# Relative logits of an attention kernel: shifted by two predicated copies with a ScalarE copy between them, in place of a masked product and a reduction

## The chip, the core and the metric

The kernel runs on one core of one Trainium2 chip. The metric is the device time of one execution in microseconds, lower is better. Three executions of the kernel before are known; their median is 3522.76 us.

## The reference

The input is an image batch x of 2 x 128 x 256 x 256. Two layers are applied, each `x = x + f(_gn(x))`. The first f is halo attention on windows of 8 x 8 queries and 12 x 12 keys with 4 heads of 32 channels; the second f is a 3 x 3 convolution on 128 channels. The change touches the logits of the attention:

```python
q = q * SCALE
attn = jnp.einsum('bnd,bmd->bnm', q, k)
attn = attn + rel_pos_emb(q, rel_height, rel_width) + FIXED_MASK
attn = jax.nn.softmax(attn, axis=-1)
out = jnp.einsum('bnm,bmd->bnd', attn, v)
```

`rel_pos_emb` takes, for each query, the products of q with a table of relative positions and shifts each query's row of products by the position of that query in its window (`rel_to_abs`), once for the width and once for the height. `FIXED_MASK` is minus infinity on all but one position in four, so the kernel splits image and windows by parity: 4 parities (PAR), each with 4 x 4 queries (QS = 4) and 6 x 6 keys (KS = 6, KN = 36). For one axis there are then RN = 9 products for each query, of which a query uses 6 that follow one another, starting at 0, 1, 2 or 3 by the query's place.

## The kernel before

After the weights and the first image's statistics, the attention stage runs over 128 **units** (a strip of 8 rows, left or right half; 64 units for each image). Each unit has four **groups**, numbered n over all units; g = 0 to 3 is the group's place in its unit. A group is 8 pairs of a window row and a parity row (PAIRS = 8) on 128 partitions (queries of two parities, 4 heads, 16 queries each). The loop is written out in full: each engine's program goes through the units u and, in each, through g; what stands in one pass of it is called a **step** here. In a step each engine works on several groups at once, the younger ones at an earlier state: `on(n - 1, GT)` stands for the group before this one. Each engine runs its instructions strictly in the order written, and semaphores (`wait_ge`, `then_inc`) tie the engines together.

In one step, in this order:

- TensorE (PE): scores of group n with the 18 relative products behind each 36 scores into `ps_s[g % 2]` (L595; it waits for `s2_done` of the group two before, which frees that buffer), values (L605), output (L622, which needs `pt1_done`), transposes (L548), the projections of q and k for a later unit (L532, L537), output projection (L637).
- VectorE (DVE): the sum over the masked products `brel` of group n-1 (L668), the sums of the exponentials of group n-2 (L672, waits for `exp_done`), the copy of the relative products of group n out of PSUM (L677), reciprocals (L683), the residual sum (L692, waits for `y_mm`), scores plus relative logits of group n-1 (L699, gives `s2_done`), row maxima (L705, gives `max_done`), in one step of each unit two `bn_stats` (L718), the masked copy of q (L726), in the steps g = 1 and 2 a maximum or minimum over the tile (L733), and in units 0 to 59 further `bn_stats` for the second image's moments in the step g = 3 (L742).
- ScalarE (ACT): values out of PSUM (`vf`, L775), output out of PSUM (`of`, L780), first half of the transposed probabilities (`pt`, L787), k (`kf`, L764), second half of `pt` (L792), the exponential of group n-1 (L796, waits for `sub_done`), in the steps g = 3 and g = 0 the normalisation of half a unit's rows (`own_rows`, L840), and the cast of z to half precision (`high`, L851).
- GpSimd (POOL): the sum of the two axes' relative logits of group n-1 (`erel`, L868), the normalised probabilities of group n-2 (`d`, L875), the masked products `prod` of group n (L884, two instructions), the subtraction of the maximum from the scores of group n-1 (L891, waits for `max_done`, gives `sub_done`), and the low part of z (L900, L902).

The shift of the relative logits is thus done by arithmetic: POOL multiplies the four candidates of each of the 6 keys with a 0/1 mask `shift`, and DVE adds the four. A third stage after the attention (L972 to L1117) is the convolution.

Of the kernel before, what the change touches and what calls it, by code (L numbers as in the profile page):

```python
# [5 lines left out]
F32 = mybir.dt.float32  # L6
# [80 lines left out]
def conv_preact_program(nc, x_in, wqkv_in, wout_in, rel_in, wconv_in, bias_in, ident_in, gsum_in,  # L87
                        shift_in, edge_in, own_head_in, x1_dram, out):
    with ExitStack() as ctx:
# [9 lines left out]
        gsum = sb("gsum", 128, F32)  # L99
        shift = sb("shift", 2 * QS, F32)  # L100
        own_head = sb("own_head", HEADS, F32)
# [175 lines left out]
        with ExitStack() as pa:  # L277
# [16 lines left out]
            with nc.Block() as block:  # L294
                @block.sync
                def _(sp):
                    sp.dma_start(raw[:, 0:3 * C], wqkv_in).then_inc(w_loaded, 16)
                    sp.dma_start(raw[:, 3 * C:3 * C + 2 * RN], rel_in).then_inc(w_loaded, 16)
                    sp.dma_start(raw[:, SPANS[1][0]:SPANS[1][1]], wout_in).then_inc(w_loaded, 16)
                    sp.dma_start(raw[:, SPANS[2][0]:SPANS[2][1]], wconv_in).then_inc(w_loaded, 16)  # L300
                    sp.dma_start(bias[:], bias_in).then_inc(w_loaded, 16)
                    sp.dma_start(ident[:], ident_in).then_inc(w_loaded, 16)
                    sp.dma_start(gsum[:], gsum_in).then_inc(w_loaded, 16)
                    sp.dma_start(shift[:], shift_in).then_inc(w_loaded, 16)
                    sp.dma_start(edge[:], edge_in).then_inc(w_loaded, 16)
                    sp.dma_start(own_head[:], own_head_in).then_inc(w_loaded, 16)

                    def load(row, r):
                        sp.dma_start(abuf[:, r * A_ROWS * W:(r + 1) * A_ROWS * W],
                                     x_in[:, bass.ds(row, A_ROWS), :]  # L310
                                     .rearrange("p a b -> p (a b)")).then_inc(x_loaded[r], 16)
                    for r in range(A_RING):
                        load(r * A_ROWS + PAD, r)
                    with sp.bass.Fori(0, A_TILES // A_RING - 1, engines=[sp.engine], hint_back_edge=True) as i:
                        for r in range(A_RING):
                            row = sp.snap((i * A_RING + (A_RING + r)) * A_ROWS + PAD)
                            sp.wait_ge(x_used, i * A_RING + r + 1)
                            load(row, r)
                    for r in range(2):
                        sp.dma_start(view(xb, 0, 128, r * ZR * LC, [[LC, ZR], [1, LC]]),  # L320
                                     x_in[:, 0:ZR, (UW - PAD) * r:(UW - PAD) * r + LC]).then_inc(first_loaded[r], 16)
# [67 lines left out]
        with ExitStack() as pb:  # L389
            names = ("zf_done", "zh_done", "zl_done", "q_mm", "k_mm", "kf_done", "qb_done", "s_mm", "rel_out", "prod_done",  # L390
                     "b_done", "e_done", "s2_done", "max_done", "sub_done", "exp_done", "sum_done", "rcp_done",
# [14 lines left out]
            NS = PAIRS * KN  # L406
            rel = sb("rel", 2 * PAIRS * 2 * RN, F32, pb)
            prod = sb("prod", 2 * PAIRS * KS * QS, F32, pb)
            brel = sb("brel", 2 * PAIRS * KS, F32, pb)
            erel = sb("erel", NS, F32, pb)  # L410
# [114 lines left out]
            def _(pe):  # L525
# [114 lines left out]
                units(pe, body)  # L640

            @block.vector
            def _(dve):
# [12 lines left out]
                def body(u, s, slot, on):  # L656
                    h = slot % 2
                    for g in range(GROUPS):
# [5 lines left out]
                        by_pair = lambda t, b: view(t, 0, 128, b * NS, [[KN, PAIRS], [1, KN]])  # L664
                        if on(n - 1, GT):

                            dve.wait_ge(sem["prod_done"], n)
                            dve.tensor_reduce(brel[:], view(prod, 0, 128, 0, [[QS, 2 * PAIRS * KS], [1, QS]]),  # L668
                                              AX.X, ALU.add).then_inc(sem["b_done"], 1)
                        if on(n - 2, GT):  # L670
# [3 lines left out]
                        if on(n, GT):  # L674
                            dve.wait_ge(sem["s_mm"], n + 1)
                            need(dve, sem["prod_done"], n - 1)
                            dve.tensor_copy(view(rel, 0, 128, b0 * PAIRS * 2 * RN, [[2 * RN, PAIRS], [1, 2 * RN]]),  # L677
                                            view(ps_s[g % 2], 0, 128, KN, [[KR, PAIRS], [1, 2 * RN]])
                                            ).then_inc(sem["rel_out"], 1)
                        if on(n - 2, GT):  # L680
# [3 lines left out]
                        if on(u - 2 if g else u - 3, UNITS):  # L684

                            xu, xp, xh = (u - 2, g - 1, h) if g else (u - 3, PAR - 1, 1 - h)
                            if xp == 0:
# [6 lines left out]
                                                     oscale[:, 0:1], view(x1, 0, 128, off, dims), ALU.mult, ALU.add  # L694
                                                     ).then_inc(sem["x1_done"], 1)
                        if on(n - 1, GT):
                            dve.wait_ge(sem["e_done"], n)
# [59 lines left out]
            def _(act):  # L757
# [9 lines left out]
                def body(u, s, slot, on):  # L767
                    h = slot % 2
                    for g in range(GROUPS):
# [6 lines left out]
                        if on(n - 4, GT):  # L776
# [5 lines left out]
                                     view(ps_o, 0, 128, 0, [[GW * QN, PAR], [1, GW * QN]])  # L782
                                     ).then_inc(sem["of_done"], 1)
                        if on(n - 3, GT):
                            act.wait_ge(sem["t_mm"], n - 2)
# [72 lines left out]
            def _(pool):  # L858
                def body(u, s, slot, on):
                    h = slot % 2  # L860
                    for g in range(GROUPS):
                        n = u * GROUPS + g
                        b0, b1 = g % 2, 1 - g % 2
                        if on(n - 1, GT):
# [3 lines left out]
                            pool.tensor_tensor(view(erel, 0, 128, 0, [[KN, PAIRS], [KS, KS], [1, KS]]),  # L868
                                               view(brel, 0, 128, 0, [[KS, PAIRS], [0, KS], [1, KS]]),
                                               view(brel, 0, 128, PAIRS * KS, [[KS, PAIRS], [1, KS], [0, KS]]),  # L870
                                               ALU.add).then_inc(sem["e_done"], 1)
                        if on(n - 2, GT):
# [5 lines left out]
                                               ).then_inc(sem["norm_done"], 1)  # L878
                        if on(n, GT):
                            pool.wait_ge(sem["rel_out"], n + 1)  # L880
                            need(pool, sem["b_done"], n)
                            for ax in range(2):

                                last = pool.tensor_tensor(  # L884
                                    view(prod, 0, 128, ax * PAIRS * KS * QS, [[KS * QS, PAIRS], [QS, KS], [1, QS]]),
                                    view(rel, 0, 128, b0 * PAIRS * 2 * RN + ax * RN, [[2 * RN, PAIRS], [1, KS], [1, QS]]),
                                    view(shift, 0, 128, ax * QS, [[0, PAIRS], [0, KS], [1, QS]]), ALU.mult)
                            last.then_inc(sem["prod_done"], 1)
                        if on(n - 1, GT):
# [274 lines left out]
```

## Time and profile before

| what | us |
|---|---|
| median of 3 executions | 3522.76 |
| lowest and highest | 3522.46, 3523.82 |
| the profiled execution | 3521.84 |
| its span, from first to last instruction | 3520.1 |

The attention stage lies between about 111 us (first L726) and 2442 us (end of the last L726) of the span. Busy shares over the whole span: PE 93%, DVE 94%, ACT 80%, POOL 75%. TensorE's granted clock is 1.00 in both stretches that the windows below compare. A busy share is an average; the order of the instructions of one unit, and who waits for whom, is read from the timeline.

### The profile page before, as it was taken

The numbers are of one execution on the slowest core, as the hardware profiler recorded it, in microseconds if no ns is written. First come the engines' busy times: TensorE is split into PE (matmuls) and PEld (weight loads), VectorE is DVE, ScalarE is ACT, GpSimd is POOL, SyncE is SP. The second block draws the span as 40 slices with busy tenths as digits, with TensorE's granted clock in tenths as the row PEclk, the third lists the DMA queues.
The fourth block names the chain that finished last, engine by engine and source line by source line (L and its number), as shares of the span: only waits on it lengthen the run. The fifth ranks groups of instructions, "written<-read, shape, count | busy, mean of one in ns | idle before, by whom it ended". The sixth has DMA issues, their size and how long they took to land. (4 is left out here: it accounts for less than half of the span.)

```text
span 3520.1 us, 135736 instructions
## 1 busy us (share of the span) xinstructions
PE 3280.4 (93%) x55822; PEld 2222.0 (63%) x55822; DVE 3314.1 (94%) x5655; ACT 2810.3 (80%) x4951; POOL 2643.7 (75%) x3839
## 2 busy tenths in 40 slices
PE   0699999999999999899999999999699999999999
PEld 0477777777777777677777777777244444444444
DVE  9799999999999999999999999999799888888887
ACT  0788888888888889799999999998667777777774
POOL 1688888888888878788888888888556665656664
PEclk9999999999999999999999999999799999999999
DMA  9334433443344333233333333332433443434332
GB/s 401 105 108 120 123 117 108 120 123 117 107 121 123 111 87 93 75 93 93 93 93 93 93 93 93 93 92 71 161 135 147 154 156 148 150 150 158 150 147 86
DMA packets 433702, 431.58 MB, mean 123 GB/s; under 512 B 10176, under 2 KB 406336, under 8 KB 414656
## 3 DMA queue, kind: packets, MB, share of 16 engines
q1 hardware_dynamic: 433088, 422.91, 37.3%
q8 instruction: 444, 7.27, 0.9%
q14 instruction: 170, 1.39, 0.1%
HBM read 288.39 MB, written 134.48 MB: 120 GB/s over the span
## 5 line engine op out<-in xcount | busy, mean ns | idle before, releaser
L1117 POOL TENSOR_TENSOR sb_tf<-sb_cf 128x1024 f32<-128x1024 f32 x256 | 610.1, 2384 | 416.0 <-DVE sb_tl L1098 386.7
L595 PEld LDWEIGHTS ps_s<-sb_kf,sb_qb 128*64 128x64 f32 x16384 | 523.5, 138 | 186.0 <-issue 111.0
L726 DVE TENSOR_TENSOR sb_qb<-ps_q,sb_own_head 128x1024 f32<-128x1024 f32 x512 | 621.0, 1213 | 10.5 <-PE ps_q L532 10.1
L1003 PE MATMUL ps_c<-sb_th,sb_wc_h 128*128 128x512 f16 x1536 | 586.2, 382 | 23.6 <-DVE sb_tl L1098 23.6
L595 PE MATMUL ps_s<-sb_kf,sb_qb 128*64 128x54 f32 x16384 | 592.0, 225 | 14.2 <-issue 9.0
L868 POOL TENSOR_TENSOR sb_erel<-sb_brel 128x288 f32<-128x288 f32 x512 | 351.3, 686 | 315.3 <-DVE sb_brel L668 272.9
L1003 PE MATMUL ps_c<-sb_th,sb_wc_l 128*128 128x512 f16 x1536 | 585.3, 381 | 0.0
L1003 PE MATMUL ps_c<-sb_tl,sb_wc_h 128*128 128x512 f16 x1536 | 585.1, 381 | 0.0
L884 POOL TENSOR_TENSOR sb_prod<-sb_rel,sb_shift 128x192 f32<-128x192 f32 x1024 | 502.8, 512 | 1.4 <-DVE sb_rel L677 1.4
L1032 ACT CAST sb_th<-sb_tf 128x1024 f16<-128x1024 f32 x256 | 263.9, 1043 | 274.5 <-POOL sb_tf L1117 273.4
L1098 DVE TENSOR_TENSOR sb_tl<-sb_tf,sb_th 128x1024 f16<-128x1024 f32 x256 | 424.6, 1659 | 17.1 <-ACT sb_th L1032 17.1
L605 PE MATMUL ps_v<-sb_wq_h,sb_zz 128*64 128x128 f16 (+1 forms) x8192 | 434.0, 220 | 1.9 <-issue 1.7
L902 POOL TENSOR_TENSOR sb_zz<-sb_zf,sb_zz 128x264 f16<-128x264 f32 (+1 forms) x512 | 376.3, 735 | 78.6 <-ACT sb_zz L851 78.6
L1088 DVE SCALAR_TENSOR_TENSOR sb_oc<-ps_c,sb_wscale,sb_oc 128x1024 f32<-128x1024 f32 x256 | 322.5, 1280 | 80.7 <-PE ps_c L1003 80.4
L796 ACT ACTIVATE sb_scores<-sb_scores,sb_alpha 128x288 f32<-128x288 f32 x512 | 274.4, 536 | 154.4 <-POOL sb_scores L891 143.9
L764 ACT COPY sb_kf<-ps_k 128x576 f32<-128x576 f32 x512 | 331.0, 646 | 72.2 <-PE ps_k L537 71.5
L637 PE MATMUL ps_y<-sb_of,sb_wo 128*128 128x256 f32 x1024 | 335.7, 410 | 45.9 <-DVE sb_x L692 33.7
L605 PE MATMUL ps_v<-sb_wq_l,sb_zz 128*64 128x128 f16 (+1 forms) x4096 | 376.0, 220 | 0.3 <-issue 0.3
L605 PEld LDWEIGHTS ps_v<-sb_wq_h,sb_zz 128*64 128x64 f16 (+1 forms) x8192 | 372.5, 110 | 5.0 <-issue 4.5
L1024 ACT ACTIVATE sb_cf<-sb_xc,sb_dtab,sb_ctab 128x32 f32<-128x32 f32 (+2 forms) x768 | 357.3, 552 | 17.8 <-DMA sb_xc<-x 17.8
L622 PE MATMUL ps_o<-sb_pt,sb_vf 124*32 124x64 f32 x16384 | 336.6, 222 | 24.9 <-ACT sb_pt L792 24.5
L875 POOL TENSOR_TENSOR sb_d<-sb_scores,sb_srcp 128x288 f32<-128x288 f32 x512 | 342.5, 669 | 10.3 <-DVE sb_srcp L683 6.9
(131 smaller groups left out, 7564.4 us busy)
## 6 DMA issues: line engine op xcount, KB each, us to landing
sb_xc<-x SPq DMA_DIRECT2D x64, 1280.0 KB, 5.4
sb_x<-rows SPq DMA_DIRECT2D x128, 512.0 KB, 4.0
x<-sb_x SPq DMA_DIRECT2D x128, 512.0 KB, 3.8
out<-sb_oc SPq DMA_DIRECT2D x64, 1024.0 KB, 3.9
sb_xb<-rows SPq DMA_DIRECT2D x124, 520.0 KB, 5.9
sb_abuf<-rows SPq DMA_DIRECT2D x16, 2048.0 KB, 12.3
sb_st<-rows SPq DMA_DIRECT2D x64, 512.0 KB, 5.1
sb_xb<-rows SPq DMA_DIRECT2D x4, 780.0 KB, 11.0
```

Of the source, the lines that this page charges most:

```text
L595: last = pe.matmul(s_at, qb[:, qc:qc + QB], kf[:, kc:kc + KR], start=True, stop=True)
L605: last = pe.matmul(ps_v[hi * HK:hi * HK + keys, p * C:(p + 1) * C], z_at(z, vslot, p, GW * WK * vg + hi * HSTEP, [[1, keys]]), w[:, 2 * C: ...
L622: last = pe.matmul(o_at, v_at, p_at, start=True, stop=True)
L726: dve.tensor_tensor(view(qb, 0, 128, vh * QBW + p * NW * QB, [[QB, NW], [QN, HEADS], [1, QN]]), view(ps_q, 0, 128, 0, [[QN, NW], [0, HEADS ...
L868: pool.tensor_tensor(view(erel, 0, 128, 0, [[KN, PAIRS], [KS, KS], [1, KS]]), view(brel, 0, 128, 0, [[KS, PAIRS], [0, KS], [1, KS]]), view ...
L875: pool.tensor_tensor(view(d, 0, 128, b0 * DB, [[HK, 4], [DLO, 2], [1, KN]]), view(sp_, 0, 128, b0 * NS, [[KN, PAIRS], [1, KN]]), view(srcp ...
L884: last = pool.tensor_tensor(view(prod, 0, 128, ax * PAIRS * KS * QS, [[KS * QS, PAIRS], [QS, KS], [1, QS]]), view(rel, 0, 128, b0 * PAIRS ...
L902: pool.tensor_tensor(z_at(zl, vslot, p, first, dims), view(zf, 0, 128, (vslot % 2) * PAR * PLANE + p * PLANE + first, dims), z_at(zh, vslo ...
L1003: last = pe.matmul(m_at, wt[:, tap], t_at(z), start=(c == 0), stop=(c == 8))
L1024: last = act.activation(view(cf, 0, 128, c0 + off, dims), view(xc, 0, 128, r + off, dims), ACT.Identity, bias=dtab[:, col], scale=ctab[:, ...
L1098: dve.tensor_tensor(view(tl, 0, 128, at, [[CW, PAIRROWS], [1, W]]), view(tf, 0, 128, k * TF, [[W, PAIRROWS], [1, W]]), view(th, 0, 128, at ...
L1117: pool.tensor_tensor(tf[:, k * TF:(k + 1) * TF], view(cf, 0, 128, c0 + ra * W, [[2 * W, PAIRROWS], [1, W]]), view(cf, 0, 128, c0 + rb * W, ...
```

## The change

The masked products and their sum go. A query's shift is 0 to 3 columns, two bits; the table `turn` holds both bits for both axes as integers. DVE copies, where the upper bit is set, the products from two columns on over the first 7 columns, in place in PSUM (`by_two`). ACT then copies the first 6 columns out of PSUM into `brel` (`rel_out`), in its step between `of` and the first `pt`. DVE copies, where the lower bit is set, the 6 columns from one column on out of PSUM over that (`b_done`), in its step between the residual sum and the scores. `brel` has two buffers now, `rel` and `prod` are gone, and POOL's `erel` reads `brel` of group n-1 from its buffer. The diff below is cut; its loop parts come in the order VectorE, ScalarE, GpSimd, then the tables on the host.

```diff
-            rel = sb("rel", 2 * PAIRS * 2 * RN, F32, pb)
-            prod = sb("prod", 2 * PAIRS * KS * QS, F32, pb)
-            brel = sb("brel", 2 * PAIRS * KS, F32, pb)
+            brel = sb("brel", 2 * 2 * PAIRS * KS, F32, pb)
...
+            def rel_at(g, step, cols):
+                return view(ps_s[g % 2], 0, 128, KN + step, [[KR, PAIRS], [RN, 2], [1, cols]])
+            def turned_by(bit, cols):
+                return view(turn, 0, 128, 2 * bit, [[0, PAIRS], [1, 2], [0, cols]])
+            def brel_at(b):
+                return view(brel, 0, 128, b * 2 * PAIRS * KS, [[2 * KS, PAIRS], [KS, 2], [1, KS]])
...
-                        if on(n - 1, GT):
-                            dve.wait_ge(sem["prod_done"], n)
-                            dve.tensor_reduce(brel[:], view(prod, 0, 128, 0, [[QS, 2 * PAIRS * KS], [1, QS]]),
-                                              AX.X, ALU.add).then_inc(sem["b_done"], 1)
...
                         if on(n, GT):
                             dve.wait_ge(sem["s_mm"], n + 1)
-                            need(dve, sem["prod_done"], n - 1)
-                            dve.tensor_copy(view(rel, 0, 128, b0 * PAIRS * 2 * RN, [[2 * RN, PAIRS], [1, 2 * RN]]),
-                                            view(ps_s[g % 2], 0, 128, KN, [[KR, PAIRS], [1, 2 * RN]])
-                                            ).then_inc(sem["rel_out"], 1)
+                            dve.copy_predicated(rel_at(g, 0, KS + 1), turned_by(0, KS + 1), rel_at(g, 2, KS + 1)
+                                                ).then_inc(sem["by_two"], 1)
...
+                        if on(n, GT):
+                            dve.wait_ge(sem["rel_out"], n + 1)
+                            dve.copy_predicated(brel_at(b0), turned_by(1, KS), rel_at(g, 1, KS)
+                                                ).then_inc(sem["b_done"], 1)
...
+                        if on(n, GT):
+                            act.wait_ge(sem["by_two"], n + 1)
+                            need(act, sem["e_done"], n - 1)
+                            act.copy(brel_at(b0), rel_at(g, 0, KS)).then_inc(sem["rel_out"], 1)
...
-                        if on(n, GT):
-                            pool.wait_ge(sem["rel_out"], n + 1)
-                            need(pool, sem["b_done"], n)
-                            for ax in range(2):
-                                last = pool.tensor_tensor(
-                                    view(prod, 0, 128, ax * PAIRS * KS * QS, [[KS * QS, PAIRS], [QS, KS], [1, QS]]),
-                                    view(rel, 0, 128, b0 * PAIRS * 2 * RN + ax * RN, [[2 * RN, PAIRS], [1, KS], [1, QS]]),
-                                    view(shift, 0, 128, ax * QS, [[0, PAIRS], [0, KS], [1, QS]]), ALU.mult)
-                            last.then_inc(sem["prod_done"], 1)
...
-    shift = np.concatenate([(QS - 1 - part[:, None] % QS == np.arange(QS)),
-                            (QS - 1 - (part[:, None] // QS) % QS == np.arange(QS))], axis=1).astype(np.float32)
+    steps = np.stack([QS - 1 - part % QS, QS - 1 - part // QS % QS], axis=1)
+    turn = np.concatenate([steps // 2, steps % 2], axis=1).astype(np.uint32)
```

## Rows read from the trace of the kernel before

**Rows 1.** First line of the profile's page: the span of the profiled execution.

```profile
span 3520.1 us, 135736 instructions
```

**Rows 2.** Busy time by stretch: PE, PEld, DVE, ACT, POOL; clock; DMA share; GB/s.

```profile
400.00:1150.00 750.00, 729.44 (x16196) 554.15 (x16192) 744.34 (x1539) 652.27 (x1215) 641.66 (x1134) 1.00 0.39 116
1600.00:2400.00 800.00, 781.85 (x18095) 625.79 (x18095) 788.00 (x1624) 728.22 (x1360) 711.70 (x1265) 1.00 0.34 92
```

**Rows 3.** DVE timeline (start, us, what): `bn_stats` of step g = 0, distant units.

```profile
416.93 1.28 DVE L718 BATCH_NORM_STATS2 sb_stats<-sb_x 128x6 f32<-128x512 f32 x2
...
1232.16 1.28 DVE L718 BATCH_NORM_STATS2 sb_stats<-sb_x 128x6 f32<-128x512 f32 x2
...
1612.81 1.28 DVE L718 BATCH_NORM_STATS2 sb_stats<-sb_x 128x6 f32<-128x512 f32 x2
...
2427.57 0.68 DVE L718 BATCH_NORM_STATS2 sb_stats<-sb_x 128x6 f32<-128x512 f32 x1
```

**Rows 4.** DVE timeline, second image, a whole step g = 1 and its end.

```profile
2022.57 0.54 DVE L668 TENSOR_REDUCE sb_brel<-sb_prod 128x96 f32<-128x384 f32 x1
2023.03 0.44 DVE L672 TENSOR_REDUCE sb_ssum<-sb_scores 128x8 f32<-128x288 f32 x1
2023.39 0.30 DVE L677 COPY sb_rel<-ps_s 128x144 f32<-128x144 f32 x1
2023.60 0.19 DVE L683 RECIPROCAL sb_srcp<-sb_ssum 128x8 f32<-128x8 f32 x1
2023.71 0.43 DVE L692 SCALAR_TENSOR_TENSOR sb_x<-ps_y,sb_oscale,sb_x 128x256 f32<-128x256 f32 x1
2024.06 0.45 DVE L699 TENSOR_TENSOR sb_scores<-ps_s,sb_erel 128x288 f32<-128x288 f32 x1
2024.54 0.45 DVE L705 TENSOR_REDUCE sb_smax<-sb_scores 128x8 f32<-128x288 f32 x1
2024.91 1.21 DVE L726 TENSOR_TENSOR sb_qb<-ps_q,sb_own_head 128x1024 f32<-128x1024 f32 x1
2026.04 1.21 DVE L733 TENSOR_REDUCE sb_tmax<-sb_x 128x4 f32<-128x1024 f32 x1
2027.17 0.54 DVE L668 TENSOR_REDUCE sb_brel<-sb_prod 128x96 f32<-128x384 f32 x1
```

**Rows 5.** ACT timeline of the same unit: own rows, then a step's chain.

```profile
2018.14 1.33 ACT L840 ACTIVATE sb_zf<-sb_xb,sb_shift_t,sb_rstd_t 128x520 f32<-128x520 f32 x1
2019.36 0.43 ACT L851 CAST sb_zz<-sb_zf 128x264 f16<-128x264 f32 x1
...
2022.32 0.54 ACT L796 ACTIVATE sb_scores<-sb_scores,sb_alpha 128x288 f32<-128x288 f32 x1
2022.76 1.33 ACT L840 ACTIVATE sb_zf<-sb_xb,sb_shift_t,sb_rstd_t 128x520 f32<-128x520 f32 x1
2024.17 0.42 ACT L851 CAST sb_zz<-sb_zf 128x264 f16<-128x264 f32 x1
2024.62 0.58 ACT L775 COPY sb_vf<-ps_v 124x512 f32<-124x512 f32 x1
2025.11 0.38 ACT L780 COPY sb_of<-ps_o 128x256 f32<-128x256 f32 x1
2025.37 0.59 ACT L787 COPY sb_pt<-ps_t 64x512 f32<-64x512 f32 x1
...
2027.12 0.54 ACT L796 ACTIVATE sb_scores<-sb_scores,sb_alpha 128x288 f32<-128x288 f32 x1
```

**Rows 6.** POOL timeline, the step after: idle before in brackets, with its releaser.

```profile
2027.79 0.69 POOL L868 TENSOR_TENSOR sb_erel<-sb_brel 128x288 f32<-128x288 f32 x1 [0.64 <-DVE sb_brel L668]
2029.17 0.98 POOL L884 TENSOR_TENSOR sb_prod<-sb_rel,sb_shift 128x192 f32<-128x192 f32 x2
2030.11 0.67 POOL L891 TENSOR_TENSOR sb_scores<-sb_scores,sb_smax 128x288 f32<-128x288 f32 x1
```

**Rows 7.** ACT timeline of that step: the exponential and what it waited for.

```profile
2030.82 0.54 ACT L796 ACTIVATE sb_scores<-sb_scores,sb_alpha 128x288 f32<-128x288 f32 x1 [0.23 <-POOL sb_scores L891]
```

More of the change, by code:

```diff
@@ L87, in conv_preact_program @@
 def conv_preact_program(nc, x_in, wqkv_in, wout_in, rel_in, wconv_in, bias_in, ident_in, gsum_in,
-                        shift_in, edge_in, own_head_in, x1_dram, out):
+                        turn_in, edge_in, own_head_in, x1_dram, out):
     with ExitStack() as ctx:
@@ L99, in conv_preact_program @@
         gsum = sb("gsum", 128, F32)
-        shift = sb("shift", 2 * QS, F32)
+        turn = sb("turn", 4, U32)
         own_head = sb("own_head", HEADS, F32)
@@ L303, in _ @@
                     sp.dma_start(gsum[:], gsum_in).then_inc(w_loaded, 16)
-                    sp.dma_start(shift[:], shift_in).then_inc(w_loaded, 16)
+                    sp.dma_start(turn[:], turn_in).then_inc(w_loaded, 16)
                     sp.dma_start(edge[:], edge_in).then_inc(w_loaded, 16)
@@ L389, in conv_preact_program @@
         with ExitStack() as pb:
-            names = ("zf_done", "zh_done", "zl_done", "q_mm", "k_mm", "kf_done", "qb_done", "s_mm", "rel_out", "prod_done",
+            names = ("zf_done", "zh_done", "zl_done", "q_mm", "k_mm", "kf_done", "qb_done", "s_mm", "rel_out", "by_two",
                      "b_done", "e_done", "s2_done", "max_done", "sub_done", "exp_done", "sum_done", "rcp_done",
@@ L868, in body @@
                             pool.tensor_tensor(view(erel, 0, 128, 0, [[KN, PAIRS], [KS, KS], [1, KS]]),
-                                               view(brel, 0, 128, 0, [[KS, PAIRS], [0, KS], [1, KS]]),
-                                               view(brel, 0, 128, PAIRS * KS, [[KS, PAIRS], [1, KS], [0, KS]]),
+                                               view(brel, 0, 128, b1 * 2 * PAIRS * KS, [[2 * KS, PAIRS], [0, KS], [1, KS]]),
+                                               view(brel, 0, 128, b1 * 2 * PAIRS * KS + KS,
+                                                    [[2 * KS, PAIRS], [1, KS], [0, KS]]),
                                                ALU.add).then_inc(sem["e_done"], 1)
@@ L1153 @@
         "groups": groups,
-        "shift": shift,
+        "turn": turn,
         "edge": np.concatenate([first, final], axis=1).astype(np.float32),
```

## The prediction

> **What bounds the kernel now.** I read the page's first line, then the busy times of one stretch per image, then the starts of one instruction that comes once in a unit, and last the timelines of one unit. The span is 3520.1 us [rows 1]; the profiled execution took 3521.84, 1.7 us more, and stands 0.9 us under the median of 3522.76, so a change of the span is added to the median as it is. Only the attention stage is touched. In it DVE is busy 99.2% of the stretch in the first image and 98.5% in the second, PE 97.3% and 97.7%, ACT 87% and 91%, POOL 86% and 89% [rows 2]. The bound is DVE in the first image, and DVE with PE close behind in the second. A unit takes (1232.16 - 416.93) / 44 = 18.53 us in the first image and (2427.57 - 1612.81) / 46 = 17.71 us in the second [rows 3]; the first pays for the second image's moments (L742). Of the 128 units I count 57 of the long kind and 66 of the short kind as steady, and leave out five that fill the pipeline or lie in the disturbed spot around 1240 us.
>
> The busy shares don't say in what order the engines wait for each other. That is in the timelines. DVE's step is a dense row of instructions, each starting a little before the one in front ends [rows 4]. ACT's steps are uneven: at g = 3 and g = 0 the own rows (L840) push everything behind them back by 2019.36 - 2018.14 = 1.22 us and 2024.17 - 2022.76 = 1.41 us [rows 5]. Today DVE hardly feels that: between ACT's exponential (which DVE's sums need in the next step) and the next exponential, DVE needs nothing of ACT.
>
> **The parts.** From DVE go the reduction (0.46 us from its start to the next start) and the copy L677 (0.21), in every group [rows 4]. Predicated copies are in no row. The nearest rows are the copy of 144 elements (0.30) and the scores of 288, which read PSUM and SBUF (0.45): 0.15 / 144 = 1.04 ns an element and 0.15 us fixed. That gives 0.27 us for the first copy (112 elements) and 0.25 for the second (96); overlapping the next instruction by 0.09 as L677 does, they hold DVE for 0.18 and 0.17. Cheap end: the 8-element reciprocal, which holds DVE for 0.11 [rows 4]. Dear end: a second pass over the elements, 0.12 and 0.10 more. I take the middle, as both operand kinds are in those rows. So DVE's own load falls by 0.67 - 0.35 = 0.32 us a group, 1.28 a unit: to 0.985 x 17.71 - 1.28 = 16.16, and in the first image to 0.992 x 18.53 - 1.28 = 17.10.
>
> The Trainium skill, "VectorE: DVE Perf Modes", section on the TRN2 errata, prices a copy out of PSUM at 120 cycles of 0.96 GHz plus one per element. By an estimate from it the two copies take 0.24 and 0.23 us, and the sum below would come to 18.67 us a unit and about 3594 us; for L677 it gives 0.275 where the row has 0.30, so the row decides.
>
> ACT gains a copy of 96 elements. Its copies of 256 take 0.38 and of 512 about 0.58 [rows 5], 0.8 ns an element: 0.25 us, with 0.18 (no elements) as the cheap end. POOL loses its two products, 0.98 us a group [rows 6]; POOL sets no pace, but the subtraction (L891) no longer queues behind them and can start as soon as the maximum is there. The DMA of the table stays one DMA; nothing is moved on any queue but ACT's and DVE's.
>
> **The new waits are the larger part.** ACT's copy of group n comes behind `vf` and `of` in its queue, hence behind the own rows, the cast and the exponential of the step before. DVE's second predicated copy waits for it; behind that wait stand the scores, the maximum, `bn_stats`, q and tile instructions, so PE (`s2_done`), POOL and ACT's own next exponential wait too. That closes a ring: second copy, scores, maximum, subtraction, exponential, own rows, cast, `vf`, `of`, ACT's copy, second copy of the next group. I sum it from start of the second copy to the next one's start:
>
> - Second copy to exponential: 0.17 + 0.48 (L699 to L705) + 0.45 (L705) [rows 4], 0.08 to POOL (L668's end 2027.71 to 2027.79), 0.67 (L891) [rows 4, 6], 0.04 to ACT (2030.78 to 2030.82) [rows 6, 7]: 1.89 us. ACT's own way from its copy to the exponential is shorter: 0.25 + 1.89 + 0.03 = 2.17 around, against about 0.22 + (2027.12 - 2025.37 = 1.75) = 1.97 through its queue [rows 5].
> - From g = 3 to g = 0: exponential to own rows 0.44, own rows 1.22, cast 0.45, `vf` 0.49, `of` 0.26 [rows 5]: 2.86; with ACT's copy 0.25 and 0.03 to DVE, 1.89 + 2.86 + 0.28 = 5.03.
> - From g = 0 to g = 1: the same with 1.41 in place of 1.22: 3.05; 1.89 + 3.05 + 0.28 = 5.22.
> - From g = 1 to g = 2 and from g = 2 to g = 3 there are no own rows, and the ring takes 1.89 + 0.44 + 0.45 + 0.49 + 0.26 + 0.28 = 3.81. DVE's own row is longer: 0.17 + 0.48 + 0.37 + 1.13 + 1.13 + 0.36 (sums) + 0.18 (first copy) + 0.11 + 0.35 = 4.28 [rows 4], so DVE decides, twice 4.28.
>
> A unit takes 5.03 + 5.22 + 8.56 = 18.81 us, in either image, as the extra `bn_stats` at g = 3 now lie in DVE's wait. That is 0.28 more than 18.53 and 1.10 more than 17.71: 57 x 0.28 + 66 x 1.10 = 16 + 73 = 89 us. The saving on DVE is real, and turns into idle time: 18.81 - 16.16 = 2.65 and 18.81 - 17.10 = 1.71 us a unit, some 270 us in all. PE's 97.7% of 17.71 is 17.30, hidden under 18.81.
>
> Bounds: of the ring, four second copies, two first ones (where DVE decides) and two ACT copies depend on unseen prices. All cheap: 4 x 0.06 + 2 x 0.07 + 2 x 0.07 = 0.52 less, 18.29 a unit, -14 + 38 = +24 us, 3547. Both copies dear: 4 x 0.10 + 2 x 0.12 = 0.64 more, 19.45, 52 + 115 = +167, 3690.
>
> **Rivals.** *The relief of DVE comes through* (faster). If ACT reaches its copy before DVE asks for it, the ring is open and PE's 17.30 us is next: 57 x (17.30 - 18.53) + 66 x (17.30 - 17.71) = -70 - 27 = -97 us, 3426. For it: DVE is the busiest engine and loses 1.28 us a unit; POOL's subtraction comes earlier, so ACT's exponential does too (it waited 0.23 us in [rows 7]). Against it: ACT's `of` starts at 2025.11, after DVE's scores at 2024.06 [rows 4, 5]; ACT is a whole microsecond late there already. It decides if the two heavy steps together stay under what the other two leave, that is, if the unit's sum drops below the mean of old units, (57 x 18.53 + 66 x 17.71) / 123 = 18.09, or by 0.72 us, more than the cheap prices give. The Trainium skill's "Perfetto Trace Analysis", section Identifying the Most-Contended Engine, has one optimise the engine with the highest occupancy first; by that rule this rival would be the forecast.
>
> *The two meet halfway* (no change). ACT's lag at g = 0 is worked off because DVE's row at g = 1 and 2 shrinks with cheap copies, and the light steps count 4.0 and not 4.28: 18.81 - 0.56 - 0.16 = 18.09, time unchanged. Against it: 4.28 is made almost wholly of instructions that the change doesn't touch.
>
> *Predicated copies are dear* (slower still). If they take a second pass, or the copy in place within PSUM waits for its own writes, 19.45 a unit or more: 3690 and up.
>
> **How the numbers follow.** Forecast with its middle prices 3612 (3522.8 + 89), chance 0.72; dear copies 0.11; halfway 0.05; relief 0.12. The range takes in both bounds, 3547 to 3690, and leaves out the relief, most of the halfway case and the tail of dear prices. 0.2% (7 us) is about what a measurement of this kernel can tell from no change: faster 0.12, same 0.05, slower 0.83.
>
> **What would show it.** Right: units of about 18.8 us in both images alike; DVE idle some 270 us more, put down to ACT's copy into `brel`, at g = 0 and g = 1 only; DVE's busy share near 86% in the second image, POOL's down by 3.9 us a unit; the exponential no longer waiting for POOL behind the products. A first copy other than 0.27 us or a second other than 0.25 mis-sizes the sum. Wrong altogether: units near 17.3 us, or a ring that closes through PE (k or the scores) and not through ACT's own rows.

## The result, and the profile after

The kernel after takes 3615.57 us at the median, the kernel before on the same chip 3524.15: a ratio of 1.0257 (95% interval 1.0243 to 1.0272), 91.4 us slower. One of the six executions after, at a granted clock of 0.51 and 12007 us, is left out of the ratio; the median of the other five is 3615.34. The profiled execution took 3611.88 us; line numbers below are those of the kernel after (first predicated copy L681, second L701, ACT's copy L794, scores L706, exponential L807, own rows L851).

First the page's first line and its busy times, then four lines of the wait view: who waited, for whom, us in total, times, longest.

```profile
span 3610.1 us, 134713 instructions
...
PE 3268.0 (91%) x55822; PEld 2215.0 (61%) x55822; DVE 3163.6 (88%) x5655; ACT 2889.5 (80%) x5463; POOL 2168.8 (60%) x2815
```

```profile
PEld ps_s L593 <- DVE sb_scores L706: 291.2, 378, 2.5
DVE sb_brel L701 <- ACT sb_brel L794: 241.7, 257, 3.0
ACT sb_scores L807 <- POOL sb_scores L893: 136.2, 464, 1.4
DVE sb_ssum L677 <- ACT sb_scores L807: 20.1, 78, 1.4
```

DVE has become less busy (94% to 88%), POOL too (75% to 60%), and no engine is full. DVE waits 242 us for ACT's new copy, 257 times, 246 of them in the steps g = 0 and g = 1, so in two of the four steps of a unit; and PE waits behind DVE. The same two stretches as [rows 2], same columns:

```profile
400.00:1150.00 750.00, 701.43 (x15930) 545.82 (x15919) 687.37 (x1513) 666.93 (x1355) 482.38 (x797) 1.00 0.39 114
1600.00:2400.00 800.00, 742.41 (x16972) 580.42 (x16968) 687.31 (x1531) 709.77 (x1445) 512.41 (x849) 1.00 0.32 86
```

DVE is at 91.7% and 85.9%, PE at 93.5% and 92.8%. The clock is 1.00 as before, so nothing of the difference is the clock's. Now DVE's timeline (start, us, what): first the `bn_stats` that mark units, as in [rows 3], then the second copies of one unit and what stands around the long wait.

```profile
422.05 1.28 DVE L725 BATCH_NORM_STATS2 sb_stats<-sb_x 128x6 f32<-128x512 f32 x2
1213.06 1.27 DVE L725 BATCH_NORM_STATS2 sb_stats<-sb_x 128x6 f32<-128x512 f32 x2
1617.79 1.28 DVE L725 BATCH_NORM_STATS2 sb_stats<-sb_x 128x6 f32<-128x512 f32 x2
...
2002.42 0.27 DVE L681 COPY_PREDICATED ps_s<-sb_turn,ps_s 128x112 f32<-128x112 uint32 x1
...
2003.07 0.26 DVE L701 COPY_PREDICATED sb_brel<-sb_turn,ps_s 128x96 f32<-128x96 uint32 x1
...
2007.34 0.25 DVE L701 COPY_PREDICATED sb_brel<-sb_turn,ps_s 128x96 f32<-128x96 uint32 x1
...
2012.38 0.26 DVE L701 COPY_PREDICATED sb_brel<-sb_turn,ps_s 128x96 f32<-128x96 uint32 x1 [1.50 <-ACT sb_brel L794]
2012.55 0.45 DVE L706 TENSOR_TENSOR sb_scores<-ps_s,sb_erel 128x288 f32<-128x288 f32 x1
2013.03 0.45 DVE L712 TENSOR_REDUCE sb_smax<-sb_scores 128x8 f32<-128x288 f32 x1
...
2017.64 0.26 DVE L701 COPY_PREDICATED sb_brel<-sb_turn,ps_s 128x96 f32<-128x96 uint32 x1 [0.83 <-ACT sb_brel L794]
...
2021.92 0.26 DVE L701 COPY_PREDICATED sb_brel<-sb_turn,ps_s 128x96 f32<-128x96 uint32 x1
...
2428.04 1.27 DVE L725 BATCH_NORM_STATS2 sb_stats<-sb_x 128x6 f32<-128x512 f32 x2
```

A unit takes (1213.06 - 422.05) / 42 = 18.83 us in the first image and (2428.04 - 1617.79) / 43 = 18.84 in the second. Before, they differed by 0.82 us, the price of the extra `bn_stats`; now that work lies inside a wait. The steps, from second copy to second copy, take 4.27 (g = 2 to 3), 5.04 (3 to 0), 5.26 (0 to 1) and 4.28 us (1 to 2): the two behind own rows are long, and in these alone DVE waits, 1.50 and 0.83 us. These two (3 to 0 and 0 to 1), which begin with ACT's own rows, are called heavy below, the other two light. The ring's other half is on ACT's timeline, with POOL's subtraction beside it:

```profile
2007.00 0.24 ACT L794 COPY sb_brel<-ps_s 128x96 f32<-128x96 f32 x1 [0.31 <-DVE ps_s L681]
...
2009.22 0.54 ACT L807 ACTIVATE sb_scores<-sb_scores,sb_alpha 128x288 f32<-128x288 f32 x1 [0.15 <-POOL sb_scores L893]
2009.66 1.35 ACT L851 ACTIVATE sb_zf<-sb_xb,sb_shift_t,sb_rstd_t 128x520 f32<-128x520 f32 x1
2010.90 0.42 ACT L862 CAST sb_zz<-sb_zf 128x264 f16<-128x264 f32 x1
2011.34 0.59 ACT L782 COPY sb_vf<-ps_v 124x512 f32<-124x512 f32 x1
2011.82 0.38 ACT L787 COPY sb_of<-ps_o 128x256 f32<-128x256 f32 x1
2012.09 0.26 ACT L794 COPY sb_brel<-ps_s 128x96 f32<-128x96 f32 x1
2012.22 0.59 ACT L798 COPY sb_pt<-ps_t 64x512 f32<-64x512 f32 x1
...
2014.27 0.54 ACT L807 ACTIVATE sb_scores<-sb_scores,sb_alpha 128x288 f32<-128x288 f32 x1 [0.32 <-POOL sb_scores L893]
```

```profile
2013.57 0.67 POOL L893 TENSOR_TENSOR sb_scores<-sb_scores,sb_smax 128x288 f32<-128x288 f32 x1 [2.07 <-DVE sb_smax L712]
```

From the exponential at 2009.22 ACT goes without a gap through own rows, cast, `vf` and `of` to its copy at 2012.09; 0.29 us later DVE starts the second copy; scores and maximum follow, POOL subtracts, and the next exponential starts at 2014.27, 1.89 us behind the second copy. No link of that circle has slack, while DVE idles inside it. In the light step before, ACT is early and waits 0.31 us for DVE's first copy (2007.00).

### The profile page after: what moved, and what is told of

Read it like the earlier page. It is cut to its first block and busy times, and to the rows that moved or that the text cites. A ratio compares the mean times of both kernels' runs of the same rounds, so it can differ in the third digit from the quotient of the medians.

```text
span 3610.1 us, 134713 instructions
## 1 busy us (share of the span) xinstructions
PE 3268.0 (91%) x55822; PEld 2215.0 (61%) x55822; DVE 3163.6 (88%) x5655; ACT 2889.5 (80%) x5463; POOL 2168.8 (60%) x2815
## 3 DMA queue, kind: packets, MB, share of 16 engines
q14 instruction: 163, 1.33, 0.1%
## 5 line engine op out<-in xcount | busy, mean ns | idle before, releaser
L893 POOL TENSOR_TENSOR sb_scores<-sb_scores,sb_smax 128x288 f32<-128x288 f32 x512 | 343.6, 671 | 608.6 <-DVE sb_smax L712 608.6
L1100 DVE TENSOR_TENSOR sb_tl<-sb_tf,sb_th 128x1024 f16<-128x1024 f32 x256 | 426.9, 1667 | 17.4 <-ACT sb_th L1034 17.3
L807 ACT ACTIVATE sb_scores<-sb_scores,sb_alpha 128x288 f32<-128x288 f32 x512 | 274.4, 536 | 140.2 <-POOL sb_scores L893 136.2
L701 DVE COPY_PREDICATED sb_brel<-sb_turn,ps_s 128x96 f32<-128x96 uint32 x512 | 133.3, 260 | 244.5 <-ACT sb_brel L794 241.7
```

The costliest lines, as they stand in the source:

```text
L893: pool.tensor_tensor(view(sp_, 0, 128, b1 * NS, [[KN, PAIRS], [1, KN]]), view(sp_, 0, 128, b1 * NS, [[KN, PAIRS], [1, KN]]), view(smax, 0, ...
L1100: dve.tensor_tensor(view(tl, 0, 128, at, [[CW, PAIRROWS], [1, W]]), view(tf, 0, 128, k * TF, [[W, PAIRROWS], [1, W]]), view(th, 0, 128, at ...
```

## The experiments

The theory (the ring, through ACT's own rows and its late copy) has three rivals to be told apart: that the predicated copies themselves are dear, that ACT is slower because it has more work wherever that lies, and that the relief of DVE is worth nothing in this kernel anyway. All times are medians; the kernel before, measured beside each of them, stood between 3522 and 3524 us.

**The same 96 elements more on ACT, in the ring and out of it.** In one kernel an idle copy follows the exponential in the heavy steps, in the other in the light steps.

```diff
                             act.activation(sp_[:, b1 * NS:(b1 + 1) * NS], ..., ACT.Exp, ...)
+                            if g in (3, 0):        # the other kernel: (1, 2)
+                                act.copy(pad[:, b0 * 96:(b0 + 1) * 96], ident[:, 0:96])
```

> The changed kernel with one more ScalarE copy of 96 elements (SBUF to SBUF) behind the exponential in the steps g = 3 and g = 0, the steps with own rows. Ring theory: the copy lies on the ring in both steps and holds ScalarE for 0.13 to 0.28 us, so a unit of 18.84 us grows by 0.26 to 0.56 us and the time by 32 to 70 us over the changed kernel, to 3646 to 3685. Rival (the predicated copies or VectorE's load set the time): ScalarE is busy about 89% of the stage, the copy goes into its idle time, within 7 us of 3615.

> The same extra copy, as many of them, but in the steps g = 1 and g = 2, which have no own rows. Ring theory: there VectorE's own row of instructions (4.28 us) is longer than the way through ScalarE (3.8 us), ScalarE's copy into brel waits 0.31 us for VectorE, and the extra copy takes the place of that wait: within 10 us of the changed kernel's 3615. Rival (ScalarE's total load sets the time): as dear as in the other two steps, 32 to 70 us more.

In the heavy steps: 3653.94 us (ratio to the kernel before 1.0368, 1.0351 to 1.0385), 38.4 us over the kernel after. In the light steps: 3618.83 (1.0268, 1.0251 to 1.0285), 3.3 us over. ACT's timeline of the first shows what the pad holds ACT for, 2006.59 - 2006.43 = 0.16 us:

```profile
2006.43 0.25 ACT L811 COPY sb_pad<-sb_ident 128x96 f32<-128x96 f32 x1
2006.59 1.32 ACT L854 ACTIVATE sb_zf<-sb_xb,sb_shift_t,sb_rstd_t 128x520 f32<-128x520 f32 x1
```

Units take 19.16 us in the first image and 19.17 in the second: 0.33 more, twice 0.16, so each added time on ACT between exponential and copy comes out in full. In the light steps the same copy only fills the gap of 0.31 us that ACT had in front of its own copy (0.31 us of idle is printed for that row in the kernel after, at 2007.00; here it starts 0.14 us behind the end of `of`, and ACT's waits for DVE's first copy fall from 85.5 us to 14.8). ACT's load as such costs next to nothing; its place costs all. ACT's row of the second kernel:

```profile
2008.19 0.24 ACT L795 COPY sb_brel<-ps_s 128x96 f32<-128x96 f32 x1
```

**Own rows short, with the change and without it.** In both kernels own rows handle 32 elements a partition in place of 520 (0.43 us in place of 1.33), and all of `zf` is set to zero once ahead; both thus leave out most of the attention's input.

```diff
-   act.activation(view(zf, ..., [[PLANE, 2], [KS, LC // 2], [1, rn]]), view(xb, ..., [[1, 2], [2, LC // 2], [2 * LC, rn]]), ...)
+   act.activation(view(zf, ..., [[PLANE, 2], [KS, 4], [1, rn]]), view(xb, ..., [[1, 2], [2, 4], [2 * LC, rn]]), ...)
```

> The changed kernel with own rows cut from 520 columns to 32 (the rest of z stays zero, so the attention's input is left out for the most part). Ring theory: the two heavy steps shrink by about 1 us each, then VectorE's own row decides in three or four steps and PE comes next: 17.0 to 17.4 us a unit in place of 18.84, 180 to 230 us less, 3385 to 3435, and below the kernel before with the same cut. Rival (the copies or the waits between VectorE and ScalarE as such are dear): the loss against the kernel before stays, and the time falls by no more than it does there.

> The kernel before with the same cut of the own rows (most of the attention's input left out). Ring theory: VectorE is the bound there and ScalarE is not on its path: units stay at 18.5 us in the first image and fall from 17.71 to no less than 17.3 in the second, 3490 to 3522. Rival: own rows are as much on the path as after the change, and the time falls by more than 100 us.

With the change 3431.33 us (0.9741, 0.9724 to 0.9757), without it 3519.73 (0.9987, 0.9978 to 0.9997). The same change that costs 91 us where own rows are long gains 88 us where they are short. So DVE's relief is worth much, and the copies' own prices, which are the same in both, aren't the loss. Without the change short own rows bring 0.13%: the kernel before hardly feels them, as the prediction read from its timelines. Units with the change are 17.50 and 17.14 us (the first image 0.10 above the forecast), DVE's wait for ACT's copy falls from 241.7 to 61.0 us, and PE is next, busy 597.71 of 600 us in this stretch of the second image (columns as in [rows 2]):

```profile
1600.00:2200.00 600.00, 597.71 (x14001) 484.93 (x14000) 563.99 (x1261) 536.39 (x1191) 422.90 (x700) 1.00 0.36 96
```

**ACT's copy in front of `vf` and `of`.** The way from exponential to copy loses 0.49 + 0.26 us in each heavy step, and `vf` and `of` now lie behind the copy; nothing else is moved.

```diff
+                        if on(n, GT):
+                            act.wait_ge(sem["by_two"], n + 1)
+                            need(act, sem["e_done"], n - 1)
+                            act.copy(brel_at(b0), rel_at(g, 0, KS)).then_inc(sem["rel_out"], 1)
                         if on(n - 3, GT):
                             act.wait_ge(sem["v_mm"], n - 2)
...
-                        if on(n, GT):
-                            act.wait_ge(sem["by_two"], n + 1)
-                            need(act, sem["e_done"], n - 1)
-                            act.copy(brel_at(b0), rel_at(g, 0, KS)).then_inc(sem["rel_out"], 1)
```

> The changed kernel with ScalarE's copy into brel moved in front of vf and of in its step, nothing else. Ring theory: from the exponential the ring reaches the copy 0.75 us earlier, but from the copy to the next exponential ScalarE's own queue (0.13 + 0.48 + 0.27 + 0.47 + 0.68 + 0.60 = 2.63 us) is now longer than the way around (2.17), so a heavy step shrinks by about 0.3 us: a unit of 18.2 in place of 18.84, 80 us less than 3615, about 3537 (3520 to 3565). Rival (the wait between the engines as such): the order inside the step does not matter, within 10 us of 3615.

3532.41 us (1.0028, 1.0016 to 1.0039), units 18.18 and 18.19: the forecast by the ring's sum, 18.2, to 0.02 us. A heavy step gets only 0.3 to 0.4 us shorter, and not 0.75, as ACT's queue from its copy to the next exponential now takes 2.64 us without a gap (2004.94 to 2007.58), longer than the way around through DVE and POOL (2.18 in the kernel after). DVE still waits in both heavy steps, behind own rows and cast alone:

```profile
2005.21 0.27 DVE L701 COPY_PREDICATED sb_brel<-sb_turn,ps_s 128x96 f32<-128x96 uint32 x1 [0.70 <-ACT sb_brel L782]
2010.16 0.26 DVE L701 COPY_PREDICATED sb_brel<-sb_turn,ps_s 128x96 f32<-128x96 uint32 x1 [0.52 <-ACT sb_brel L782]
```

**All three copies on DVE.** ACT leaves the chain, and DVE pays for the middle copy.

```diff
+                        if on(n, GT):                       # DVE, behind the reciprocals
+                            dve.wait_ge(sem["by_two"], n + 1)
+                            need(dve, sem["e_done"], n - 1)
+                            dve.tensor_copy(brel_at(b0), rel_at(g, 0, KS)).then_inc(sem["rel_out"], 1)
...
-                            act.copy(brel_at(b0), rel_at(g, 0, KS)).then_inc(sem["rel_out"], 1)
```

> The changed kernel with the copy between the two predicated ones on VectorE (behind the reciprocals), so that ScalarE has no part in the shift. Ring theory: no ring; VectorE's load is 16.05 + 4 x 0.17 = 16.7 us a unit in the second image and 17.9 in the first, with PE's 17.1 to 17.3 and the old ring through the exponential (17.3) behind it: 17.9 and 17.4 us a unit, 50 to 75 us below the kernel before, 3450 to 3475. Rival (predicated copies as such are dear): above 3523.

3495.24 us (0.992, 0.9904 to 0.9937), units 18.15 and 17.60: faster than the kernel before, as forecast, but 20 us above the upper end. DVE's timeline shows where the first image's part of it comes from:

```profile
2008.73 0.20 DVE L686 RECIPROCAL sb_srcp<-sb_ssum 128x8 f32<-128x8 f32 x1
2008.86 0.26 DVE L690 COPY sb_brel<-ps_s 128x96 f32<-128x96 f32 x1
2009.03 0.47 DVE L699 SCALAR_TENSOR_TENSOR sb_x<-ps_y,sb_oscale,sb_x 128x256 f32<-128x256 f32 x1
2009.43 0.26 DVE L705 COPY_PREDICATED sb_brel<-sb_turn,ps_s 128x96 f32<-128x96 uint32 x1
```

From reciprocal to second copy go 0.70 us; in the kernel after the same stretch without the middle copy takes 0.47 where nothing is waited for (2002.60 to 2003.07, by the steps of [rows 4]: 0.11 + 0.35). The copy thus holds DVE for 0.23 and not 0.17, as the neighbours give up some of their overlap. DVE is busy 743.85 of 750 us in the first image, so four times 0.06 a unit come out there in full; in the second PE is at 98.7% (789.85 of 800), and why the units are 17.60 and not 17.4 was not tried.

**Out of PSUM early, predicated in SBUF.** ACT copies all raw products of the next group out behind the exponential, ahead of own rows, so nothing waits behind own rows; both predicated copies then work in place in SBUF.

```diff
+                        if on(n + 1, GT):                   # ACT, behind the exponential
+                            act.wait_ge(sem["s_mm"], n + 2)
+                            need(act, sem["e_done"], n)
+                            act.copy(view(rel, 0, 128, b1 * PAIRS * 2 * RN, [[2 * RN, PAIRS], [1, 2 * RN]]),
+                                     view(ps_s[b1], 0, 128, KN, [[KR, PAIRS], [1, 2 * RN]])
+                                     ).then_inc(sem["rel_out"], 1)
...
-                            dve.copy_predicated(brel_at(b0), turned_by(1, KS), rel_at(g, 1, KS)
+                            dve.copy_predicated(rel_at(g, 0, KS), turned_by(1, KS), rel_at(g, 1, KS)
```

> Another place for ScalarE's part: it copies all 18 relative products of the next group out of PSUM, unshifted, behind the exponential and ahead of the own rows, a step before they are needed; both predicated copies are VectorE's and work in place in SBUF. ScalarE still takes a copy off VectorE, but VectorE never waits for it behind own rows. Ring theory: no ring; VectorE's load 16.05 and 17.24 us a unit, PE's 17.1 to 17.3 next, the way through the exponential longer by 0.2 than in the version with all copies on VectorE: about 17.5 us a unit in both images, 3425 to 3465. Rival: a copy by ScalarE on this chain costs the same wherever it stands, about 3615.

A miss, 95 us over the range expected: 3560.6 (1.0112, 1.0095 to 1.0128), units 18.66 and 18.22. The waits for ACT are gone (DVE waited 1.9 us in all for the raw copy), but the second copy takes 0.66 where it took 0.26. DVE's timeline, then POOL's:

```profile
2000.55 0.32 DVE L677 COPY_PREDICATED sb_rel<-sb_turn,sb_rel 128x112 f32<-128x112 uint32 x1
...
2001.19 0.66 DVE L697 COPY_PREDICATED sb_rel<-sb_turn,sb_rel 128x96 f32<-128x96 uint32 x1
...
2008.99 0.32 DVE L677 COPY_PREDICATED sb_rel<-sb_turn,sb_rel 128x112 f32<-128x112 uint32 x1
...
2009.64 0.37 DVE L697 COPY_PREDICATED sb_rel<-sb_turn,sb_rel 128x96 f32<-128x96 uint32 x1
```

```profile
2001.01 0.67 POOL L885 TENSOR_TENSOR sb_d<-sb_scores,sb_srcp 128x288 f32<-128x288 f32 x1 [0.90 <-DVE sb_srcp L682]
...
2009.03 0.79 POOL L877 TENSOR_TENSOR sb_erel<-sb_rel 128x288 f32<-128x288 f32 x1
2009.79 0.68 POOL L885 TENSOR_TENSOR sb_d<-sb_scores,sb_srcp 128x288 f32<-128x288 f32 x1
```

The copy at 2001.19 starts inside POOL's `d`, which ends at 2001.68, and ends itself at 2001.85, 0.17 us later. The one at 2009.64 starts inside POOL's `erel`, which ends at 2009.82, and ends at 2010.01, 0.19 later. It looks like a copy that stands still until POOL's instruction is through, and the whole trace agrees: 506 of the 512 second copies start inside POOL's `d` or `erel`, and each of them ends 0.17 to 0.20 us behind that instruction; the other six take 0.32 or 0.33. Where DVE is first (2008.99, POOL's `erel` 0.04 later) the copy takes its 0.32, and `erel` 0.79 instead of some 0.70.

**The same, with the second copy directly behind the first**, ahead of the reciprocals, where POOL's `d` can't run yet since it waits for them.

```diff
+                        if on(n, GT):                       # now ahead of the reciprocals
+                            dve.wait_ge(sem["by_two"], n + 1)
+                            dve.copy_predicated(rel_at(g, 0, KS), turned_by(1, KS), rel_at(g, 1, KS)
+                                                ).then_inc(sem["b_done"], 1)
                         if on(n - 2, GT):
                             dve.wait_ge(sem["sum_done"], n - 1)
```

> The version with ScalarE's early raw copy, whose second predicated copy (both inputs in SBUF) took a median of 0.66 us against 0.26 out of PSUM. Here that copy stands directly behind the first one and ahead of the reciprocals, whose end releases POOL's instruction d. Theory of a shared path: a VectorE instruction with both inputs in SBUF waits while POOL reads SBUF; with POOL idle or ahead of d, the copy takes 0.30 to 0.35 us in most steps and a unit falls from 18.2 to 17.3 to 17.7 us, 3445 to 3490. Rival (copying in place in SBUF, one column on, is slow by itself): 0.66 us wherever it stands, within 15 us of 3560.

3509.3 us (0.996, 0.9946 to 0.9974), units 18.07 and 17.90: 51 us less than with the copy further back, and still 19 us above the forecast's range. The view by source line has least, median and greatest duration of the second copy, first of the early kernel, then of this one:

```profile
L697 DVE COPY_PREDICATED sb_rel<-sb_turn,sb_rel x512: 320/659/799, 122.1 to 2492.5; 128x96 f32<-128x96 uint32 x171
```

```profile
L681 DVE COPY_PREDICATED sb_rel<-sb_turn,sb_rel x512: 320/324/660, 122.0 to 2440.3; 128x96 f32<-128x96 uint32 x171
```

So the median falls from 659 to 324 ns by a change of place alone; the operation and its operands are the same. Where POOL is not in the way the copy takes 0.32 to 0.34 us (450 of 512, with no POOL instruction under way at their start); the other 62 start inside `erel`, 59 of them at g = 0, and take 0.64 to 0.66. So it is POOL's neighbour which stretches it, and not the copy in place in SBUF as such. Nine first copies also start inside `erel`; this one ends 0.20 us behind it (DVE's timeline, then POOL's):

```profile
2001.04 0.87 DVE L677 COPY_PREDICATED sb_rel<-sb_turn,sb_rel 128x112 f32<-128x112 uint32 x1
```

```profile
2001.01 0.70 POOL L877 TENSOR_TENSOR sb_erel<-sb_rel 128x288 f32<-128x288 f32 x1
```

These meetings are not the whole rest. The second copy now waits for the end of the first, so the two don't overlap: the first holds DVE for 0.35 us (0.34 to 0.37 in 503 of 512 steps), where it held it for 0.18 with another instruction in between, 0.7 us more a unit that the forecast left out. DVE's timeline, a step g = 1:

```profile
2006.33 0.31 DVE L677 COPY_PREDICATED sb_rel<-sb_turn,sb_rel 128x112 f32<-128x112 uint32 x1
2006.68 0.32 DVE L681 COPY_PREDICATED sb_rel<-sb_turn,sb_rel 128x96 f32<-128x96 uint32 x1
```

**Shift in PSUM, copy out last.** Both predicated copies stay in PSUM on DVE, one after the other without ACT between them, and ACT's copy goes behind the last `pt`, straight ahead of the exponential. Nothing on DVE waits for it, only POOL's `erel` of the next step.

```diff
-                            dve.wait_ge(sem["rel_out"], n + 1)
-                            dve.copy_predicated(brel_at(b0), turned_by(1, KS), rel_at(g, 1, KS)
+                            dve.wait_ge(sem["by_two"], n + 1)
+                            dve.copy_predicated(rel_at(g, 0, KS), turned_by(1, KS), rel_at(g, 1, KS)
...
+                        if on(n, GT):                       # ACT, ahead of the exponential
+                            act.wait_ge(sem["b_done"], n + 1)
+                            need(act, sem["e_done"], n - 1)
+                            act.copy(brel_at(b0), rel_at(g, 0, KS)).then_inc(sem["rel_out"], 1)
...
-                            pool.wait_ge(sem["b_done"], n)
+                            pool.wait_ge(sem["rel_out"], n)
```

> The changed kernel with both predicated copies in place in PSUM on VectorE and ScalarE's copy into brel behind both of them, between the second pt copy and the exponential; POOL's erel of the next step waits for it. ScalarE keeps its copy and VectorE waits for none of it in the same step: the first reader of brel on VectorE's side is a step away. Ring theory: no ring, units of 17.4 to 17.7 us in both images as PE (17.1) and the old way through exponential and sums come next, 3440 to 3480, the fastest so far. Rival (ScalarE's share in the shift costs wherever it stands): above 3523.

3434.76 us (0.9747, 0.9731 to 0.9763), 88.7 us faster than the kernel before and 5 us better than the forecast's lower end; units 17.54 and 17.35. DVE's timeline of a step g = 1, which waited 0.83 us for ACT in the kernel after, then a stretch of the second image (columns as in [rows 2]):

```profile
2017.45 0.43 DVE L695 SCALAR_TENSOR_TENSOR sb_x<-ps_y,sb_oscale,sb_x 128x256 f32<-128x256 f32 x1
2017.80 0.25 DVE L701 COPY_PREDICATED ps_s<-sb_turn,ps_s 128x96 f32<-128x96 uint32 x1
2017.96 0.45 DVE L706 TENSOR_TENSOR sb_scores<-ps_s,sb_erel 128x288 f32<-128x288 f32 x1
```

```profile
1600.00:2200.00 600.00, 592.45 (x13809) 479.91 (x13810) 559.93 (x1248) 566.36 (x1177) 419.60 (x691) 1.00 0.35 93
```

The second copy runs at its price, no wait, and PE is busy 98.7% (592.45 of 600); DVE's wait for the exponential, 20.1 us in the kernel after, is 81.7 here, so that way is close behind. In sum, the same operations, bar one operand's place, one line's place in ACT's queue and who waits for it, are 2.5% faster than the kernel before instead of 2.6% slower.

## Why the prediction came out as it did

**What bounds the kernel, and the ring.** Forecast 3612 us, measured 3615.57; the sum of differences was +89 us and is +91.4. Each term of the ring is in the rows: second copy to exponential 1.89 forecast, 1.89 measured (2012.38 to 2014.27); steps 5.03, 5.22 and twice 4.28 against 5.04, 5.26, 4.27 and 4.28; the unit 18.81 in either image against 18.83 and 18.84. By the same split into 57 and 66 units the measured ones give 57 x 0.30 + 66 x 1.13 = 92 us. The experiments show the cause and not only the sum: 0.16 us in the ring's heavy steps came out twice in each unit, the same copy outside it did not, moving `vf` and `of` behind the copy gave the unit that the ring's sum said (18.18 against 18.2), and short own rows did so in the second image (17.14 against 17.0 to 17.4) and nearly in the first (17.50).

**The copies' prices.** The first was put at 0.27 us and holds DVE for 0.18: 0.269 and 0.18. The second at 0.25 and 0.17: 0.260 and 0.16 to 0.17 (0.25 less the overlap of 0.09 is 0.16; the working has 0.17, which is 0.04 us a unit). A fixed part and a price per element, read from other instructions' rows, thus carried over to a predicated copy, in PSUM in place or out to SBUF. The Trainium skill, "VectorE: DVE Perf Modes", section on the TRN2 errata, had given 0.24 and 0.23; the rows decide, and they lie 0.03 above it, as L677 did before the change.

**DVE's idle time.** Forecast some 270 us, at g = 0 and g = 1 only; measured 241.7 for ACT's copy and 20.1 for the exponential, 262 in all, nearly all of it at those two places. By the busy shares DVE is idle (1 - 0.859) x 18.84 = 2.66 and (1 - 0.917) x 18.83 = 1.56 us a unit, forecast 2.65 and 1.71. That is the idle time in all: DVE was idle 0.27 and 0.15 us a unit before, so the sign listed, 270 us more, was put some 26 us too high. Busy share 86% forecast, 85.9% measured.

**What missed.** One sign listed, the exponential no longer waiting for POOL, is wrong: it waits 0.32 us in the step printed and 136.2 us in all, against 143.9 before. The prediction's own comparison, 1.97 against 2.17, already meant a wait of 0.20. ACT's own way from its copy to the exponential was put at 1.97 against 2.17 through DVE and POOL; the copy occupies ACT's queue only from 2012.09 to 2012.22, 0.13 us and not 0.22, and the way is 2.18 - 0.32 = 1.86. The step compared the two correctly, DVE and POOL's branch being the longer, so the sum didn't suffer; the sign listed was read from an end that the change moves (POOL's subtraction) without asking who feeds it (DVE's maximum, for which POOL now waits 2.07 us). POOL's fall of 3.9 us a unit is 3.7 (512.41 / 800 x 18.84 = 12.07 against 711.70 / 800 x 17.71 = 15.76): the products' duration was counted where their spacing of 0.94 in [rows 6] was due.

**The rivals.** Halfway and dear copies fall by the rows above. The relief of DVE was real, and it was the ring that kept it out of reach: once the ring was open or nearly so, with ACT's copy put last or with short own rows, the kernel fell to 3435 and 3431 us, near the 3426 worked out for that rival, with PE at 98.7% and more. The rule of the Trainium skill, "Perfetto Trace Analysis", section Identifying the Most-Contended Engine, named the right engine; what it was worth hung on where the relief put a new wait.

**The forecasts of the experiments** missed their range four times in nine, three of them in the same way. A price measured in one place was carried to another: the middle copy on DVE was priced like the second predicated copy, 0.17, and lengthened the row by 0.23; the predicated copy went from PSUM to SBUF beside POOL (0.26 to 0.66); and the first copy, with the second directly behind it, held DVE for 0.35 and not 0.18. What part of the 18.07 and 17.90 us of the last SBUF kernel is due to that, what to the meetings with POOL and what to other waits, wasn't tried. The fourth, the copy put last, came out 5 us below its range; the reason stays open.

## What to carry to other kernels

When a change cuts the busiest engine's work but makes it wait for another in the middle of its step, follow the waits until they close a circle, and add that circle for each kind of step apart: here the two steps with the long instruction (own rows) went by the circle and the other two by DVE's own row, and the busy shares alone told neither. Put the link between engines where its consumer is a whole step away: the same copy three instructions later in ACT's queue, read by POOL in the next step instead of by DVE in this one, was worth 181 us (3615.57 to 3434.76). In these runs a price from a neighbouring row held for the same operand places and the same neighbours in time; where either changed it was off by up to 0.40 us (0.26 to 0.66), so bound it anew there.

## What was unexpected in the hardware

A predicated copy with mask and data both in SBUF takes about 0.32 us alone, and up to 0.87 when it starts inside POOL's `erel` or `d`, both of which read SBUF; in the three cases printed it ended 0.17 to 0.20 us after that instruction, as in the 506 counted above. With its data in PSUM and only the mask in SBUF it isn't touched: in the kernel after, 263 of the 512 second copies start inside POOL's `d` and take 0.25 to 0.27 us, no more than the rest. One of them is the copy at 2003.07, as POOL's timeline shows:

```profile
2002.87 0.67 POOL L887 TENSOR_TENSOR sb_d<-sb_scores,sb_srcp 128x288 f32<-128x288 f32 x1 [0.55 <-DVE sb_srcp L686]
```

The Trainium skill, "SBUF — State Buffer", section Who interferes with whom, says that a DVE instruction with two SBUF inputs contends with a GpSimd instruction that reads SBUF, and that the order of issue decides which of them blocks. These traces agree: 0.66 us where POOL was first, 0.32 where DVE was.

In place within PSUM, with source and target overlapping by columns, the copy costs no more than out to SBUF: 0.253 us for 96 elements in the last kernel, 0.260 in the kernel after.
